# z's sum moved ahead of products, six low halves made on TensorE, fifteen units ahead of the expert blocks

## The chip, the cores and the metric

The kernel runs on one core of a Trainium2 chip. The metric is device time in microseconds of one execution, the median of several runs. The core has five engines with queues of their own that wait for each other by semaphores: TensorE (PE; its weight loads are PEld), VectorE (DVE), ScalarE (ACT), GpSimd (POOL) and SyncE (SP), which here only issues transfers.

## The reference

One layer of a vision tower for 8 images. A patch tokenizer of three levels gives 256 tokens of 192 features and a class token. Then a state space convolution over the 257 positions and a mixture of 8 experts, of which each row takes 2.

```python
h = _L0_tok_ref(x, ...)                       # three levels, interpolated, concatenated, @ Wf.T + bf
h = jnp.concatenate([cls_tok broadcast, h], axis=1)
h = h + _L0_attn_ref(_layernorm(h), ...)
h = h + _L0_ffn_ref(_layernorm(h), ...)
# attn: K = einsum('dn,dnl->dl', CB, exp(dA * l)).real ; y = irfft(rfft(u) * rfft(K))[:L]
# ffn:  probs = softmax(x @ w_gate); top 2, renormalised
#       h_e = gelu(x @ w_fc[e]); o_e = h_e @ w_proj[e]; sum of top_p * o_e
```

## The kernel before

Each engine's program is written out by hand, so an engine does its operations in the order of the text, and every wait stands where it is written. The stages:

- Tokens. TensorE makes the levels and fuses them: `zt` is the fused weight product per image, and `fused(0)`, `fused(1)` multiply it by the interpolation for positions 0 to 127 and 128 to 255. The rows 64 and up of `zt` are a sum on VectorE (L1022, L1026: "z's sum") of a shared part and PSUM. VectorE also makes four products (`part_done(k)`, L974) for the convolution's kernel, of which the table `xtab` is built. In between TensorE does `bounds`, bf16 products over pieces of the expert weights, from which a power of two scale for each weight is found (`scales`).
- Convolution. `transform(c)` (L1486) takes image pair c to frequencies, `products(c, f)` on VectorE multiplies by the kernel's `khat`, `inverse(c)` (L1530) takes it back. `second_stats(c)` adds it to `h` and makes the statistics of the second norm. `k0` are two rows of constants for the last position.
- Routing. Logits by small products and transposes (the last is L1521 at pair 3, `logits_back(3)`), then on VectorE the picks of the two best experts, the gates (with one Exp on ScalarE, `gexp_ready`), the ranks of rows in their expert (TensorE, L1586 and L1590), block and slot of each row, one-hot matrices `ohs`, `mvb` and their 34 small matmuls (L1598), and from these `idx`, the rows of each block. The normed rows with their gates go to `x_rows` in memory.
- Blocks. 40 blocks of 128 rows. `gather(i)` on GpSimd fetches the rows, `turn_rows` and `turned` transpose them, `up` is five f16 matmuls for each half (L1617), ScalarE does Gelu (L884, to `hs`), TensorE transposes (`turn_hidden`, L1640), ScalarE writes the f16 high half `hh` (L888), VectorE the low half `hl` (`hidden`, L1323), `down` multiplies by the projection (L1627 with `hh`, L1632 with both once `hl` is there), `output` scales by the gate, `scatter` adds to the output in memory.

Expert weights come as f32 and are used as pairs of f16, high and low. The work is cut into 24 units, three for each expert (two of w_fc: 128x768 values; one of w_proj: 128x1152). Of each unit ScalarE makes the high half (`high_parts`, L801), then VectorE the low half, the scaled weight minus the high half (`low_parts`, L1093), counted by `piece_high` and `piece_low`. A unit is loaded into one of three rooms, when the unit before it in this room has its low half. Units 0 to 10 are made ahead of the blocks, the others beside blocks 0 to 6, two a block:

```python
def gelu(i, par):
    act.wait_ge(fc_ps, i + 1)
    ... ACT.Gelu_apprx_tanh ...
    high_parts(*units_beside(i)[0:1])
    act.wait_ge(ht_ps, i + 1)
    ... hh ...
    high_parts(*units_beside(i)[1:2])
```

Before block i below 8 TensorE loads into a register which units the block's expert needs, and waits for them (`units_of_expert`, L1653); before block 8 it waits for all 24. `beside(n)` are n small products whose result nobody reads.

## Time and profile before

| | us |
|---|---|
| median of 3 runs (339.25 to 341.82) | 340.57 |
| the profiled execution | 338.73 |
| its span, first to last instruction | 336.9 |
| TensorE busy | 284.8 |
| VectorE busy | 227.9 |
| ScalarE busy | 176.0 |
| GpSimd busy | 174.5 |

All rows and stretches of time below are from the profiled execution, in us from the start of its span. Between the span and the execution's own time lie 1.8 us. The last logits are there at 136.5 us, block 0 begins at 159.7 us.

### The profile page before, as it was taken

How to read it: one execution, taken by the hardware profiler on the slowest of the kernel's cores; microseconds unless marked ns; L12 is line 12 of the kernel's file. 1: busy time of each engine (PE TensorE's matmuls, PEld its weight loads, DVE VectorE, ACT ScalarE, POOL GpSimd, SP SyncE). 2: the span in 40 equal slices, each digit the busy share in tenths (PEclk: the TensorE clock that was granted, in tenths of full speed). 3: DMA queues.
4: the chain of work that ended last, by engine and by line, in shares of the span. 5: the costliest groups of instructions: out<-in, count | busy, mean ns of one | idle time of the engine just before them, and what ended most of it. 6: DMA issues, size and time to landing. Idle time of an engine off the chain costs nothing.

```text
span 336.9 us, 7369 instructions
## 1 busy us (share of the span) xinstructions
PE 284.8 (85%) x2480; PEld 220.1 (65%) x2480; DVE 227.9 (68%) x518; ACT 176.0 (52%) x271; POOL 174.5 (52%) x149
## 2 busy tenths in 40 slices
PE   0295997999999998158799999999999999999960
PEld 0295756985555656048477788888877888887840
DVE  3899999657969976999799945544444554454430
ACT  4899973544242387820578744444444444444420
POOL 4777778321001335304347666666666667666431
PEclk9996569899999999656799999999999999999995
DMA  6968376500073312762995223232332223332200
GB/s 188 290 141 318 74 258 230 222 3 0 2 216 112 98 67 70 214 196 56 337 323 135 39 40 50 32 51 42 51 58 39 43 42 43 48 47 26 20 3 0
DMA packets 22960, 35.59 MB, mean 106 GB/s; under 512 B 5206, under 2 KB 16332, under 8 KB 22926
## 3 DMA queue, kind: packets, MB, share of 16 engines
q1 hardware_dynamic: 13262, 26.77, 25.1%
q0 software_dynamic: 8960, 7.25, 14.0%
q10 hardware_dynamic: 704, 1.10, 1.1%
q8 instruction: 23, 0.38, 0.5%
q14 instruction: 11, 0.09, 0.1%
HBM read 29.52 MB, written 7.16 MB: 109 GB/s over the span
## 4 chain that ended last, share of the span: by engine, by line
PE 68%; ACT 10%; DVE 10%; DMA 5%; issue 3%; SPq 1%; POOL 1%; POOLq 0%; DVEq 0%; ACTq 0%
PE ps L1617 20%; PE ps L1632 12%; PE ps L1640 8%; PE ps L1627 6%; PE ps L1530 5%; PE ps L1486 3%; ACT wroom L677 2%; ACT wroom L688 2%; PE ps L1421 2%; PE ps L1609 2%; DMA sroom<-a_imag 2%; DMA sroom<-x_rows,idx 2%; DMA stage<-w_proj 2%; PE ps L1374 1%; DVE wroom L1093 1%
## 5 line engine op out<-in xcount | busy, mean ns | idle before, releaser
L637 POOL DMA_INDIRECT out<-sroom,idx x40 | 64.2, 1606 | 53.2 <-DVE sroom L1316 33.7
L1617 PE MATMUL ps<-wroom,sroom 128*128 x400 | 73.2, 331 | 3.1 <-issue 2.4
L1323 DVE SCALAR_TENSOR_TENSOR sroom<-ps,wsc,sroom 128x768 f16<-128x768 f32 x40 | 40.7, 1017 | 37.6 <-ACT sroom L888 37.6
L888 ACT ACTIVATE sroom<-ps,wsc 128x768 f16<-128x768 f32 x40 | 36.0, 900 | 50.2 <-PE ps L1640 50.2
L628 POOL DMA_INDIRECT sroom<-x_rows,idx x40 | 45.4, 1134 | 29.8 <-DVE idx L1291 17.9
L884 ACT ACTIVATE sroom<-ps,wsc 128x768 f32<-128x768 f32 x40 | 36.0, 900 | 44.0 <-PE ps L1617 44.0
L1617 PEld LDWEIGHTS ps<-wroom,sroom 128*128 128x128 f16 x400 | 38.8, 99 | 26.9 <-issue 6.3
L1632 PE MATMUL ps<-wroom,sroom 128*128 x480 | 46.5, 247 | 0.2 <-DVE sroom L1323 0.2
L597 POOL DMA_INDIRECT sroom<-px,id_sb x32 | 37.5, 1170 | 9.8 <-issue 9.8
L1632 PEld LDWEIGHTS ps<-wroom,sroom 128*128 128x128 f16 x480 | 37.5, 98 | 3.1 <-issue 0.5
L604 POOL TENSOR_TENSOR rstd<-veps,mhalf 128x2 f32<-128x2 f32 (+3 forms) x11 | 9.6, 877 | 56.7 <-DVE veps L1014 56.7
L1316 DVE TENSOR_SCALAR sroom<-ps,gate 128x192 f32<-128x192 f32 x40 | 16.7, 418 | 31.0 <-PE ps L1632 29.3
L1640 PE MATMUL ps<-cst,sroom 128*128 128x128 f32 x240 | 32.7, 273 | 0.0
L1627 PE MATMUL ps<-wroom,sroom 128*128 x240 | 26.6, 246 | 1.1 <-ACT sroom L888 1.1
L1640 PEld LDWEIGHTS ps<-cst,sroom 128*128 128x128 f32 x240 | 26.4, 141 | 0.0
L1530 PE MATMUL ps<-sroom,inv_sb 128*128 128x384 f32 x64 | 21.7, 491 | 0.8 <-DVE hroom L1146 0.8
L1486 PE MATMUL ps<-uroom,fwd_sb 128*128 128x384 f32 x64 | 21.8, 491 | 0.1
L1363 PE MATMUL ps<-wroom,sroom 128*48 128x128 f32 x64 | 8.7, 302 | 15.0 <-DVE wroom L949 15.0
L1627 PEld LDWEIGHTS ps<-wroom,sroom 128*128 128x128 f16 x240 | 19.5, 98 | 1.6 <-issue 1.3
L1363 PEld LDWEIGHTS ps<-wroom,sroom 128*48 128x48 f32 x64 | 8.3, 137 | 15.2 <-issue 15.0
L1530 PEld LDWEIGHTS ps<-sroom,inv_sb 128*128 128x128 f32 x64 | 11.8, 190 | 9.3 <-issue 2.1
L1486 PEld LDWEIGHTS ps<-uroom,fwd_sb 128*128 128x128 f32 x64 | 11.9, 190 | 9.0 <-DVE wroom L1135 0.7
(275 smaller groups left out, 481.6 us busy)
## 6 DMA issues: line engine op xcount, KB each, us to landing
stage<-w_fc SPq DMA_DIRECT2D x5, 512.0 KB, 4.1
stage<-w_proj SPq DMA_DIRECT2D x5, 512.0 KB, 5.4
stage<-w_proj SPq DMA_DIRECT2D x4, 576.0 KB, 4.9
uroom<-w_fc SPq DMA_DIRECT2D x4, 512.0 KB, 6.9
uroom<-w_proj SPq DMA_DIRECT2D x4, 512.0 KB, 4.3
x_rows<-sroom SPq DMA_DIRECT2D x2, 800.0 KB
sroom<-w_fc SPq DMA_DIRECT2D x4, 384.0 KB, 4.8
sroom<-w_fc SPq DMA_DIRECT2D x8, 192.0 KB, 4.4
```

The lines of the kernel that those rows point to most:

```text
L597: nc.gpsimd.indirect_dma_start(raw0[:, half, g * B * 3:(g + 1) * B * 3], None, t["px0"], bass.IndirectOffsetOnAxis(ap=id0[:, half * GP + g ...
L628: nc.gpsimd.indirect_dma_start(xs[:, r, :], None, x_rows, bass.IndirectOffsetOnAxis(ap=idx[:, i:i + 1].bitcast(U32), axis=0), bounds_check ...
L637: nc.gpsimd.indirect_dma_start(out_rows, bass.IndirectOffsetOnAxis(ap=idx[:, i:i + 1].bitcast(U32), axis=0), o_sb[:, i % O_RING, :], None, ...
L884: nc.scalar.activation(hs[:, par].rearrange("p (k n) -> p k n", k=2), ps[:, 0:2, 0:H // 2], ACT.Gelu_apprx_tanh, scale=fc_back).then_inc(h ...
L888: nc.scalar.activation(hh[:, par].rearrange("p (k n) -> p k n", k=2), ps[:, 2:4, 0:H // 2], ACT.Copy, scale=h_scale).then_inc(hh_ready, 1)
L1323: v.scalar_tensor_tensor(out=hl[:, par].rearrange("p (k n) -> p k n", k=2), in0=ps[:, 2:4, 0:H // 2], scalar=h_scale, in1=hh[:, par].rearr ...
L1486: ins = mm(ps[:, 2 * f + k, 0:2 * D], lhsT=fwd[:, m, kt * P:(kt + 1) * P], rhs=u[:, m, 2 * c:2 * c + 2, :], start=m == 0, stop=m == 1)
L1530: ins = mm(ps[:, y_bank(c) + lt, 0:2 * D], lhsT=inv[:, kt, lt * P:(lt + 1) * P], rhs=yhat[:, kt, 2 * c:2 * c + 2, :], start=kt == 0, stop= ...
L1617: ins = mm(ps[:, half, 0:H // 2], lhsT=x3[:, par, x * P:(x + 1) * P], rhs=fc16[:, bass.ds(e * H + (w * N_FC + half * (H // 2)), H // 2)], ...
L1627: mm(ps[:, 5 + par, 0:D], lhsT=hh[:, par, k * P:(k + 1) * P], rhs=pj16[:, bass.ds(e * HT * D + (N_PJ + k * D), D)], start=k == 0, stop=False)
L1632: ins = mm(ps[:, 5 + par, 0:D], lhsT=hidden[:, par, k * P:(k + 1) * P], rhs=pj16[:, bass.ds(e * HT * D + k * D, D)], start=False, stop=k = ...
L1640: ins = nc.tensor.transpose(ps[:, 2 + k // 3, (k % 3) * P:(k % 3 + 1) * P], hs[:, par, k * P:(k + 1) * P], ident)
```

## The change

Seven edits:

1. VectorE does z's sum before the first two `part_done` products.
2. The two k0 products of TensorE move behind `transform(0)`, with a semaphore of their own and ScalarE's copy of k0 behind `first_norm(1)`.
3. VectorE does `second_stats(0)` before the low parts of units 0 to 2.
4. The low halves of units 3 to 8 are made on TensorE between the logits and the picks' matmuls: an f32 product of the unit with a scaled identity (made on VectorE after `scales`), minus an f16 product of the high half with -1 times the identity, 384 columns at a time into PSUM, which ScalarE copies out as f16 (`array_low`). Units 3 and 4 stand ahead of the ranks, 5 to 8 behind them. The 20 filling products ahead of the picks' matmuls go; those behind them write another bank.
5. ScalarE clears `xs` in place of VectorE.
6. 15 units are ready before the blocks (9 to 14 with low halves on VectorE, as it was), and the last nine beside blocks 0 to 5 in the split of `BESIDE`.
7. Rooms change. Unit 9 to 11's loads stand ahead of the writes of `x_rows` and wait for the base output to have been written, 12 to 14's stand right behind these writes, and 15 on wait until gather 1 has landed (`xs_in[1]`).

```diff
@@ -66,14 +66,15 @@
 UNITS = 3 * NE
-UNIT_ROOM = [0, 0, 1, 0, 2, 1, 0, 2]
-READY_UNITS = 11
+UNIT_ROOM = [0, 0, 1, 2, 0, 1, 2, 0]
+ARRAY_LOWS = range(3, 9)
+READY_UNITS = 15
+BESIDE = [(15, 16), (17,), (18, 19), (20,), (21, 22), (23,)]
 def units_beside(i):
-    first = READY_UNITS + 2 * i
-    return [n for n in (first, first + 1) if n < UNITS]
+    return BESIDE[i] if i < len(BESIDE) else ()
 assert D * N_FC // P == N_PJ == BOUND_PIECES * WC
@@ -384,6 +388,11 @@
             return pj16[:, at:at + HT * D], pj16[:, at + N_PJ:at + N_PJ + HT * D], w_scale[:, 1:2]
+        def low_banks(n):
+
+            at = 1 + 3 * (n % 2)
+            return ps[:, at:at + (2 if n % 3 < 2 else 3), 0:2 * D]
+
         def unit_in(n):
@@ -562,17 +572,19 @@
             sp.dma_start(out[:, NT, :], h_last[:, :]).then_inc(base_out, 16)
-            unit_loads_of(3, (0, 1))
+            sp.wait_ge(base_out, 48)
+            sp.wait_ge(x_ready, 2 * B)
+            unit_loads_of(3)
             rows = x_rows.rearrange("(b l) w -> l b w", b=B)
             sp.wait_ge(gates_ready, 1)
             sp.wait_ge(xlow_ready, B // 2 + 1)
             for lt in range(2):
                 sp.dma_start(rows[P * lt:P * lt + P], xr[:, B * lt:B * lt + B, :]).then_inc(x_out, 16)
             sp.dma_start(rows[NT], xr[0:B, 2 * B, :]).then_inc(x_out, 16)
-            unit_loads_of(3, (2,))
-            sp.wait_ge(base_out, 48)
             sp.sem_inc(landed, 1)
-            for e in range(4, NE):
+            unit_loads_of(4)
+            sp.wait_ge(xs_in[1], 16)
+            for e in range(5, NE):
                 unit_loads_of(e)
@@ -843,6 +854,8 @@
             first_norm(1)
+            act.wait_ge(k0_ps, 1)
+            nc.scalar.activation(k0[:, :, :].rearrange("p k d -> p (k d)"), ps[0:B, 6, 0:2 * D], ACT.Copy).then_inc(k0_ready, 1)
             act.wait_ge(u00_ps, 1)
@@ -870,13 +883,29 @@
             strips(3)
+            def array_low(*units):
+
+                for n in units:
+                    act.wait_ge(low_ps, n - ARRAY_LOWS[0] + 1)
+                    _, low, _ = unit_parts(n)
+                    banks = low_banks(n)
+                    nc.scalar.activation(low.rearrange("p (k n) -> p k n", n=2 * D), banks, ACT.Copy).then_inc(piece_low, 1)
+
             act.wait_ge(xlow_ready, B // 2)
             nc.scalar.activation(iota16, bc(C["iota_s"], 2, TILES), ACT.Copy).then_inc(iota_ready, 1)
-            high_parts(*range(6, 9))
-
+            act.wait_ge(piece_low, ARRAY_LOWS[0])
+            array_low(3)
+            high_parts(6)
+            array_low(4)
             act.wait_ge(gap_ready, 1)
             nc.scalar.activation(rs[:, 5], rs[:, 4], ACT.Exp).then_inc(gexp_ready, 1)
-            high_parts(9, 10)
+            high_parts(7, 8)
+            array_low(5, 6)
+            nc.scalar.activation(xs, bc(bc(C["ones"][:, 0], 1, XS_RING), 2, XW), ACT.Copy, scale=0.0).then_inc(xs_clear, 1)
+            array_low(7)
+            high_parts(9)
+            array_low(8)
+            high_parts(10, 11, 12, 13, 14)
             def gelu(i, par):
@@ -1016,8 +1045,6 @@
                 return n
-            part_done(0)
-            part_done(1)
             dve.wait_ge(zs_ps, 1)
@@ -1026,6 +1053,8 @@
                             bc(bc(z_shared[ROW0:P, :], 1, 2), 1, 4), ALU.add).then_inc(z_sb, 1)
+            part_done(0)
+            part_done(1)
             part_done(2)
@@ -1185,12 +1215,16 @@
             scales()
+            dve.wait_ge(scale_ready, 1)
+            for w in range(2):
+                own.inc(v.tensor_scalar(scaled_ident[:, w], ident, w_scale[:, w:w + 1], None, ALU.mult))
+            v.tensor_scalar(minus16, ident, -1.0, None, ALU.mult).then_inc(turns_ready, 1)
             mean_times_root(3, n3, nmr_ready)
             products(1, 0)
             products(1, 1)
             first_norm_last()
+            n0 = second_stats(0)
             low_parts(0, 1, 2)
-            n0 = second_stats(0)
             products(2, 0)
@@ -1206,10 +1240,7 @@
             pair_logits(2)
-            low_parts(3, 4)
             own.inc(v.memset(lg[:, 2 * B], 0.0))
-            v.memset(xs, 0.0).then_inc(xs_clear, 1)
-
             own.inc(v.tensor_copy(ids16, C["ids"]))
@@ -1324,13 +1355,16 @@
                                        op0=ALU.mult, op1=ALU.subtract).then_inc(hl_ready, 1)
-            low_parts(5, 6, 7)
+            dve.wait_ge(piece_low, ARRAY_LOWS[-1] + 1)
+            low_parts(9)
             turned(0, 0)
             gates(0)
-            low_parts(8, 9, 10)
+            low_parts(10, 11)
             turned(1, 1)
             gates(1)
+            low_parts(12, 13)
             hidden(0)
+            low_parts(14)
             low_parts(*units_beside(0)[0:1])
@@ -1467,10 +1501,8 @@
                 for b in range(2):
-                    mm(dst, lhsT=fwd_k[:, b, kt * P:(kt + 1) * P], rhs=kt_sb[:, :, b], start=b == 0, stop=b == 1)
-
-            mm(ps[0:B, 6, 0:D], lhsT=C["half0"], rhs=ytab[:, 0, :, 0], start=True, stop=True)
-            mm(ps[0:B, 6, D:2 * D], lhsT=C["ones"], rhs=sm[:, 13], start=True, stop=True).then_inc(khat_ps, 1)
+                    ins = mm(dst, lhsT=fwd_k[:, b, kt * P:(kt + 1) * P], rhs=kt_sb[:, :, b], start=b == 0, stop=b == 1)
+            ins.then_inc(khat_ps, 1)
             def transform(c):
@@ -1489,6 +1521,8 @@
             transform(0)
+            mm(ps[0:B, 6, 0:D], lhsT=C["half0"], rhs=ytab[:, 0, :, 0], start=True, stop=True)
+            mm(ps[0:B, 6, D:2 * D], lhsT=C["ones"], rhs=sm[:, 13], start=True, stop=True).then_inc(k0_ps, 1)
             pe.wait_ge(trace_ready, 1)
@@ -1582,6 +1616,24 @@
             logits_back(3)
+            def array_low(*units):
+
+                for n in units:
+                    pe.wait_ge(piece_high, n + 1)
+                    if n < ARRAY_LOWS[0] + 2:
+                        pe.wait_ge(lg_ready, B // 2)
+                    else:
+                        pe.wait_ge(piece_low, n - 1)
+                    high, _, _ = unit_parts(n)
+                    banks = low_banks(n)
+                    for k in range(2 if n % 3 < 2 else 3):
+                        part = slice(2 * D * k, 2 * D * k + 2 * D)
+                        mm(banks[:, k], lhsT=scaled_ident[:, n % 3 // 2], rhs=unit_buffer(n)[:, part], start=True, stop=False)
+                        ins = mm(banks[:, k], lhsT=minus16, rhs=high[:, part], start=False, stop=True)
+                    ins.then_inc(low_ps, 1)
+
+            pe.wait_ge(turns_ready, 1)
+            array_low(3, 4)
             pe.wait_ge(oh_ready, 1)
@@ -1590,15 +1642,14 @@
             ins.then_inc(rank_ps, 1)
-            pe.wait_ge(vec_own, marks["blocks"])
-            beside(20)
+            array_low(5, 6, 7, 8)
             for k in range(2 * TILES):
                 if k % TILES == 0:
                     pe.wait_ge(pick_ready, k // TILES + 1)
                 ins = mm(ps[:, 0, 0:NBLK], lhsT=ohs[:, k // TILES, :, k % TILES], rhs=mvb[:, k // TILES, :, k % TILES],
                          start=k == 0, stop=k == 2 * TILES - 1)
             ins.then_inc(slot_ps, 1)
-            beside(50)
+            beside(50, 7)
             def turn_rows(i):
@@ -1657,6 +1708,7 @@
             e_before = expert(0)
+            pe.wait_ge(piece_low, ARRAY_LOWS[-1] + 1)
             turn_rows(0)
```

On VectorE in the token stage, before; L974 are the products, L1022 and L1026 z's sum, L1034 the statistics:

```order
L999 TENSOR_TENSOR wroom<-wroom 128x1536 [waits vec_own]
L1001 TENSOR_TENSOR sroom<-sroom,wroom 128x192 [waits vec_own]
L974 TENSOR_TENSOR wroom<-wroom 128x1536 [waits xsin_ready,xenv_ready] x2
L1022 COPY sroom<-ps 64x192 [waits zs_ps]
L1026 TENSOR_TENSOR sroom<-ps,sroom 64x1536 [waits z_sb,z_ps,zs_sb]
L974 TENSOR_TENSOR wroom<-wroom 128x1536 [waits xsin_ready,xenv_ready] x2
L1034 BN_STATS stats<-hroom 128x6 [waits h_sb] x8
L1037 BN_AGGR mv<-stats 128x2 [waits vec_own]
```

and now, where they are L1003, L1049, L1053 and L1063:

```order
L1028 TENSOR_TENSOR wroom<-wroom 128x1536 [waits vec_own]
L1030 TENSOR_TENSOR sroom<-sroom,wroom 128x192 [waits vec_own]
L1049 COPY sroom<-ps 64x192 [waits zs_ps]
L1053 TENSOR_TENSOR sroom<-ps,sroom 64x1536 [waits z_sb,z_ps,zs_sb]
L1003 TENSOR_TENSOR wroom<-wroom 128x1536 [waits xsin_ready,xenv_ready] x4
L1063 BN_STATS stats<-hroom 128x6 [waits h_sb] x8
L1066 BN_AGGR mv<-stats 128x2 [waits vec_own]
```

The sum stands ahead of all four products.

On ScalarE in the routing, before; L801 is a high part, L878 the Exp, L884 Gelu, L888 `hh`:

```order
L874 ACTIVATE sroom<-cst 128x2176 [waits xlow_ready]
L801 ACTIVATE wroom<-uroom,wsc 128x768 [waits units_in3]
L801 ACTIVATE wroom<-uroom,wsc 128x768 [waits units_in4]
L801 ACTIVATE wroom<-uroom,wsc 128x1152 [waits units_in5]
L878 ACT_TABLE_LOAD
L878 ACTIVATE rs<-rs 128x17 [waits gap_ready]
L801 ACTIVATE wroom<-sroom,wsc 128x768 [waits units_in0]
L801 ACTIVATE wroom<-sroom,wsc 128x768 [waits units_in1]
L884 ACT_TABLE_LOAD
L884 ACTIVATE sroom<-ps,wsc 128x768 [waits fc_ps]
L801 ACTIVATE wroom<-stage,wsc 128x1152 [waits units_in2]
L888 ACTIVATE sroom<-ps,wsc 128x768 [waits ht_ps]
```

and now; L812 is a high part, L892 a low half copied out of PSUM, L901 the Exp, L913 Gelu, L917 `hh`:

```order
L895 ACTIVATE sroom<-cst 128x2176 [waits xlow_ready]
L892 ACTIVATE wroom<-ps 128x768 [waits low_ps,piece_low]
L812 ACTIVATE wroom<-uroom,wsc 128x768 [waits units_in3]
L892 ACTIVATE wroom<-ps 128x768 [waits low_ps]
L901 ACT_TABLE_LOAD
L901 ACTIVATE rs<-rs 128x17 [waits gap_ready]
L812 ACTIVATE wroom<-uroom,wsc 128x768 [waits units_in4]
L812 ACTIVATE wroom<-uroom,wsc 128x1152 [waits units_in5]
L892 ACTIVATE wroom<-ps 128x1152 [waits low_ps]
L892 ACTIVATE wroom<-ps 128x768 [waits low_ps]
L904 ACTIVATE sroom<-cst 128x1000
```

Exp has two copies, each waiting for TensorE, and one high part ahead of it, where it had three high parts.

On VectorE at the entry into the blocks, before, from `turned(1)`; L1301 is `turned`, L1323 `hidden`, L1316 `output`:

```order
L1301 COPY sroom<-ps 128x384 [waits bt_ps]
L1306 TENSOR_TENSOR gsel<-sroom 128x8
L1308 TENSOR_REDUCE gate<-gsel 128x1 [waits gate_seen]
L1323 SCALAR_TENSOR_TENSOR sroom<-ps,wsc,sroom 128x768 [waits hh_ready]
L1093 SCALAR_TENSOR_TENSOR wroom<-stage,wsc,wroom 128x1152 [waits piece_high]
L1301 COPY sroom<-ps 128x384 [waits bt_ps]
L1306 TENSOR_TENSOR gsel<-sroom 128x8
L1308 TENSOR_REDUCE gate<-gsel 128x1 [waits gate_seen]
L1093 SCALAR_TENSOR_TENSOR wroom<-hroom,wsc,wroom 128x768 [waits piece_high]
L1316 TENSOR_SCALAR sroom<-ps,gate 128x192 [waits pj_ps,gate_seen]
L1093 SCALAR_TENSOR_TENSOR wroom<-hroom,wsc,wroom 128x768 [waits piece_high]
L1323 SCALAR_TENSOR_TENSOR sroom<-ps,wsc,sroom 128x768 [waits hh_ready]
```

and now, from the low parts behind `gates(1)`; L1123 is a low part, L1332 `turned`, L1354 `hidden`, L1347 `output`:

```order
L1123 SCALAR_TENSOR_TENSOR wroom<-sroom,wsc,wroom 128x768 [waits piece_high] x2
L1354 SCALAR_TENSOR_TENSOR sroom<-ps,wsc,sroom 128x768 [waits hh_ready]
L1123 SCALAR_TENSOR_TENSOR wroom<-stage,wsc,wroom 128x1152 [waits piece_high]
L1123 SCALAR_TENSOR_TENSOR wroom<-uroom,wsc,wroom 128x768 [waits piece_high]
L1332 COPY sroom<-ps 128x384 [waits bt_ps]
L1337 TENSOR_TENSOR gsel<-sroom 128x8
L1339 TENSOR_REDUCE gate<-gsel 128x1 [waits gate_seen]
L1123 SCALAR_TENSOR_TENSOR wroom<-uroom,wsc,wroom 128x768 [waits piece_high]
L1347 TENSOR_SCALAR sroom<-ps,gate 128x192 [waits pj_ps,gate_seen]
L1123 SCALAR_TENSOR_TENSOR wroom<-uroom,wsc,wroom 128x1152 [waits piece_high]
L1354 SCALAR_TENSOR_TENSOR sroom<-ps,wsc,sroom 128x768 [waits hh_ready]
```

Between `hidden(0)` and `hidden(1)` there are four low parts, which were three.

## Rows read from the trace of the kernel before

**Rows 1.** Page, chain that ended last: shares of the span by engine.
```profile
PE 68%; ACT 10%; DVE 10%; DMA 5%; issue 3%; SPq 1%; POOL 1%; POOLq 0%; DVEq 0%; ACTq 0%
```

**Rows 2.** Timeline 51 to 71: start us, us, engine, line, operation, [idle before <-releaser].
```profile
51.51 1.44 ACT L716 ACTIVATE sroom<-ps 64x1536 f32<-64x1536 f32 x1 [2.24 <-PE ps L1432]
...
55.63 1.76 DVE L1026 TENSOR_TENSOR sroom<-ps,sroom 64x1536 f32<-64x1536 f32 x1
...
57.50 4.28 PE L1421 MATMUL ps<-sroom 128*128 128x192 f32 x16 [2.22 <-issue]
...
65.22 0.60 ACT L722 ACTIVATE hroom<-sroom 128x384 f32<-128x384 f32 x1 [1.34 <-DMA sroom<-px,id_sb]
...
69.63 1.03 PE L1461 MATMUL ps<-cst,wroom 128*32 128x32 f32 x96 [0.73 <-DVE wroom L1046]
...
70.59 2.57 PEld L1421 LDWEIGHTS ps<-sroom 128*128 128x128 f32 x16
```

**Rows 3.** Timeline, k0's product, a low part, the second inverse.
```profile
75.99 0.85 PE L1472 MATMUL ps<-wroom,cst 128*8 128x192 f32 x2
...
100.33 1.42 DVE L1093 SCALAR_TENSOR_TENSOR wroom<-stage,wsc,wroom 128x1152 f16<-128x1152 f32 x1 [0.76 <-ACT wroom L801]
...
102.83 1.53 PE L1530 MATMUL ps<-sroom,inv_sb 128*128 128x384 f32 x4 [0.83 <-DVE hroom L1146]
```

**Rows 4.** Timeline of the routing.
```profile
136.22 0.33 PE L1521 MATMUL ps<-cst,sroom 128*128 128x128 f32 x1
...
140.89 1.28 ACT L878 ACT_TABLE_LOAD   x1
...
142.56 0.22 ACT L878 ACTIVATE rs<-rs 128x17 f32<-128x17 f32 x1 [0.39 <-DVE rs L1234]
...
150.99 2.83 PE L1598 MATMUL ps<-sroom 128*128 128x40 f16 x34 [0.84 <-DVE sroom L1276]
...
154.43 0.20 DVE L1291 TENSOR_TENSOR idx<-ps,idx_f 128x40 int32<-128x40 f32 x1
```

**Rows 5.** Timeline (an f32 inverse) and page (ScalarE's copy for `hh`).
```profile
114.09 5.33 PE L1530 MATMUL ps<-sroom,inv_sb 128*128 128x384 f32 x16
...
L888 ACT ACTIVATE sroom<-ps,wsc 128x768 f16<-128x768 f32 x40 | 36.0, 900 | 50.2 <-PE ps L1640 50.2
```

**Rows 6.** Timeline and one window (columns in rows 8) of the entry into the blocks.
```profile
156.84 1.48 POOL L628 DMA_INDIRECT sroom<-x_rows,idx  x1 [0.30 <-issue]
...
159.72 1.80 PE L1617 MATMUL ps<-wroom,sroom 128*128 x10 [0.56 <-DVE sroom L1301]
...
164.86 1.02 DVE L1323 SCALAR_TENSOR_TENSOR sroom<-ps,wsc,sroom 128x768 f16<-128x768 f32 x1 [0.96 <-ACT sroom L888]
...
172.71 1.15 PE L1632 MATMUL ps<-wroom,sroom 128*128 x12
...
164.86:171.25 6.39, 6.25 (x43) 4.14 (x42) 5.20 (x9) 3.44 (x5) 0.24 (x1) 0.76 1.02 339
```

**Rows 7.** SyncE's issue of a load, its use on ScalarE; gathers of L628.
```profile
91.92 0.33 SPq L546 DMA_DIRECT2D sroom<-w_fc  x1
...
95.96 0.93 ACT L801 ACTIVATE wroom<-sroom,wsc 128x768 f16<-128x768 f32 x1 [2.38 <-DMA sroom<-w_fc]
...
DMA to landing us min/median/max: 2.2/2.7/7.4
```

**Rows 8.** Windows: stretch, length, busy us (count) per engine, PEclk, DMA share, GB/s.
```profile
137.00:137.50 0.50, 0.00 (x0) 0.00 (x0) 0.34 (x3) 0.50 (x1) 0.50 (x1) 0.73 1.02 316
...
152.00:154.00 2.00, 2.00 (x28) 2.00 (x27) 1.78 (x8) 0.00 (x0) 0.00 (x0) 0.50 0.00 0
```

**Rows 9.** Register loads of L1653; windows of blocks 3 to 7, 8 to 13.
```profile
L1653 PEldq TENSOR_LOAD <-blk_units x8: 298/320/490, 157.2 to 191.0; - x8
...
174.91:196.67 21.76, 20.36 (x185) 16.19 (x186) 19.04 (x34) 16.19 (x18) 15.51 (x10) 1.00 0.43 95
...
196.67:220.35 23.68, 23.68 (x225) 19.28 (x223) 11.60 (x31) 10.80 (x12) 15.81 (x12) 1.00 0.30 46
```

16 lines of the change are left out of this document (10 added, 6 removed).

## Prediction

> **What bounds the kernel now.** I read the page first. TensorE carries 68% of the chain that ended last, ScalarE and VectorE 10% each [rows 1]. An average over stages doesn't say what a step is worth, so I followed the chain in order of time and asked at each touched place which wait ends last. It is another in each: in the token stage TensorE stands idle for VectorE's z sum [rows 2]; between 77 and 136 us TensorE itself is the chain, with one hole of 0.83 us [rows 3]; in the routing (137 to 155 us) a string of small VectorE operations and one Exp of ScalarE; then the gathers; then 40 blocks of the MLP, in which TensorE is packed. The profiled execution took 338.73 us, 1.84 under the median of 340.57, so I work out a difference and take it from the median.
>
> **z's sum ahead of the x products.** The sum takes 1.76 us and starts at 55.63, behind two of the four products, though ScalarE's copy, its other condition, ends at 52.95. TensorE idles 2.22 us for it before fusing the first half at 57.50 [rows 2]. Moved ahead, it runs 53.0 to 54.8, the fusing starts at 55.3 when TensorE's own bound matmuls end, and since the hole is gone it may run at the second half's speed, 2.87 us for the same 16 records against 4.28. That is up to 3.6 us on TensorE, but not on the end: the second half needs a ScalarE copy at 65.22 which waits for a gather from memory [rows 2], and the change doesn't touch that. All that can follow is the 0.73 us by which the regrouping at 69.63 waits for VectorE. VectorE's products now end 0.8 us later (at 61.7), and TensorE, idle before them, may be at its lower clock in what follows. So 0.4 to 0.7; I take 0.5.
>
> **k0 after the first transform.** The two small products (the first took 0.85 us at 75.99 [rows 3]) move behind the transform. TensorE does the same work in either order. What can be had is that the first of VectorE's products is ready earlier, and a wait of about 0.15 us in the second transform goes. I take 0.15; ScalarE's copy of k0 and VectorE's wait for it fall in idle time.
>
> **Second statistics before three low parts.** TensorE's second inverse waits 0.83 us for VectorE, which is held by the low part that ends at 101.75 [rows 3]. The statistics go first now, so all 0.83 us are gained; TensorE is next, since everything else it needs lies earlier. The low parts hold the next products by no more than they held the statistics. The three tiny operations for the scaled identities (VectorE, after the scales) fall in slack of several us. So far 1.5 us (1.2 to 1.7), and it is carried to the last logits at 136.55 [rows 4].
>
> **Low halves on TensorE in the routing.** VectorE loses two low parts and a memset before it picks, and could begin some 1.9 us sooner. But the Exp of the gates stands between the picks and the rest of its string, and ScalarE gets work ahead of it. Before, Exp waited 0.39 us, for VectorE, and ran at 142.56 [rows 4]. Now (in times of before): the logits are copied at about 136.8; TensorE makes unit 3 as two f32 products of 384 columns and two f16 ones. The f32 ones cost 5.33/8 = 0.67 us [rows 5], the f16 ones 1.80/10 = 0.18 [rows 6]: 1.7 us a unit, so 138.6 and 140.3 for units 3 and 4. ScalarE copies unit 3 (0.90, as for `hh` [rows 5]) to 139.5, makes a high half (0.93 [rows 7]) to 140.4, copies unit 4 to 141.3, loads its table (1.28) to 142.6. Exp at 142.6: as before, to a tenth. The 1.9 us that VectorE gains are spent waiting for ScalarE. After that its string is as long as it was, and `idx` comes at 154.43 [rows 4], less only the 1.5 us.
> TensorE then makes units 5 to 8: 2 times 1.7 and 2 times 2.55 us, 8.5 in all, from about 142.4 to 150.9, just when the one-hot matrices are ready (its first sum ran at 150.99 [rows 4]). If it is at its lower clock for part of this, it is late by up to 2 us; the picks ran at the lower clock before and would now run faster, which pays for about 1.4. I take 0.2 us of loss.
> Unit 12's to 14's loads now stand in SyncE's queue right behind the writes of the rows, and the first gather waits for those. No DMA ran from 152 to 154 [rows 8], so the writes had at least 3 us before the gather at 155.4: nothing, and at most 1 us if they share their time with 1.3 MB of loads.
>
> **Entry into the blocks.** Here the loads of units 15 on are held until gather 1 has landed. Before, gather 1 was issued at 156.84 and block 1's rows were waited for; that wait goes. But block 0's ScalarE now makes unit 15's high half between its Gelu and `hh`, and that unit's load isn't issued before gather 1 has landed. In times of before: gather 1 lands at 156.84 + 2.7 (the median; 2.2 at least, 7.4 at most [rows 7]) = 159.5. The load takes 4.0 us (issue 91.92, use 95.96 [rows 7]): 163.7 with the semaphore. High half to 164.7, `hh` to 165.7; so VectorE's hidden(0) starts at 165.7 instead of 164.86 [rows 6].
> From there to hidden(1) VectorE was busy 5.20 of 6.39 us [rows 6]. It now has one low part more (15, of 1.0) and one is a projection unit (17, 1.41 in place of 1.0): 6.6 busy, 6.8 with gaps. So hidden(1) starts at 172.5 and ends 173.5; TensorE's second part of down(1), which began at 172.71 [rows 6], begins 0.8 us later in these times. The range of this loss is 0 (gather at 2.2 us, gaps closed) to 2.5 (a load of 5 us beside the other gathers).
>
> **Fifteen units ahead, nine beside blocks.** Blocks 3 to 7 took 21.76/5 = 4.35 us each, the six after them 23.68/6 = 3.95 [rows 9]. One would blame the units made beside them. But TensorE was idle for only 1.40 us of the five, always ahead of the up matmuls and with no engine waited for; the eight register loads of line 1653, 0.32 us each, stand there, one in each block below 8 [rows 9], and the change keeps them. VectorE and ScalarE get slack that nobody waits for: nothing.
>
> **The sum.** Gains 0.5 + 0.15 + 0.83 = 1.5; losses 0.2 in the routing and 0.8 at the entry: 0.5 us faster. 340.57 - 0.5 = 340.1 us; the profiled execution would be near 338.2.
>
> **A page weighed against the rows.** The load of unit 15 took 4.0 us by its row. The Trainium skill (DMA: Bandwidth & Descriptors, the section on the fixed cost) gives about 2.0 us plus bytes over 436 GB/s, by which 384 KB would land in some 2.9 us. By that rule the entry would lose nothing and the kernel would come out near 339.2; the row is from the same transfer in this kernel, and stands.
>
> **Rivals.** (A) *The entry isn't held.* If unit 15 lands before block 0's Gelu is through, only TensorE's turn of the hidden rows is left to wait for: up(0) ended at 161.52 [rows 6], Gelu, turn and `hh` take 0.9, 0.8 and 0.9, so hidden(0) starts at 164.1. VectorE reaches hidden(1) at 170.9 and ends 171.9, 0.8 us ahead of before; if it also finds gather 1's rows early and makes its low parts 12 and 13 while it waits, another 1.0. With the 1.5 of the front that is 3.3: 337.3. Against it: the load isn't issued before gather 1 has landed, which is 159.0 at the earliest. Chance 0.2.
> (B) *The clock in the routing: slower than before.* TensorE stood idle after the last logits, its granted clock fell inside the half microsecond from 137.0 and was 0.50, the lower level of 1.2 GHz, in the routing [rows 8]. If the new f32 products don't keep it at the upper one, units 3 and 4 cost 3.4 us each instead of 1.7, and Exp comes at 146.0, 3.4 us late, with all of VectorE's string behind it. Units 5 to 8 would take 17 us, and the picks' matmuls queue behind them on TensorE: from 145 to 162, against 153.8 for their end before. So 3.4 to 8 us are lost, less the 1.5 of the front and less some of the entry's wait: +2 to +6, and as the case's own time 344.5. It decides as soon as Exp is over 2 us late. For it: TensorE idles again for a microsecond between unit 4 and the ranks. Against it: the products that keep it busy are back to back right after the logits. Chance 0.18.
> (C) *The front gives nothing*, since the second half's fusing waits for its gather and the later stages are bound by other things, while the entry costs its 0.8 to 2.5: 341.3 to 343. Chance 0.1.
> The Trainium skill (TensorE: Matmul & The Clock Gate, what's actually happening) says that the throttled state is the default and activity releases it; by this rule B would need an idle TensorE, and the trace agrees that it fell while idle.
>
> **How the numbers follow.** Forecast 0.52, A 0.2, B 0.18, C 0.1. About 1% (3.4 us) is what a measurement of this kernel tells from no change. Faster than 337.2: half of A and more, since gains of the token stage that I cut to 0.5 may come whole (0.15), and the forecast's tail (0.04). Slower than 344.0: B's larger part (0.12) and late rows or loads (0.03). The range reaches into both, 336.9 to 344.2.
>
> **What would show it.** In the profile of after: fusing of the first half at 55.3 with no hole; no idle before the second inverse; the last logits at about 135.0; Exp not before 141; the clock through units 3 to 8 at its upper level; `idx` at about 153; unit 15's high half waiting for a DMA between Gelu and `hh` of block 0; the spacing of blocks 3 to 7 still near 4.4. I am wrong if Exp comes earlier, if TensorE is at half clock in the routing, or if blocks 2 to 7 shorten.

## The result, and the profile after

| | before | after |
|---|---|---|
| median, us | 338.72 (18 runs) | 335.81 (18 runs) |
| lowest to highest | 337.26 to 341.82 | 333.02 to 337.85 |
| profiled execution | 338.73 | 334.90 |
| its span | 336.9 | 333.1 |

The ratio of after to before, of their means, is 0.9897, 95% interval 0.9872 to 0.9923: 3.5 us faster (2.6 to 4.3); the medians lie 2.9 us apart. The forecast was 0.5 us, 340.1 with a range from 336.9; the measured 335.81 lies below it. The median of before was 340.57 with three runs and is 338.72 with 18, so 1.85 of the 4.3 us between forecast and result lie in the base, and the other 2.4 in the steps.

I cut both executions at the same five starts of instructions. "Head end" is VectorE's last step ahead of z's sum (51.36 before, 50.20 after).

| stretch | before | after | change | forecast |
|---|---|---|---|---|
| start to head end | 51.36 | 50.20 | -1.16 | 0 |
| to the second half's fusing | 19.23 | 17.99 | -1.24 | -0.5 |
| to the gates' Exp | 71.97 | 70.53 | -1.44 | -0.98 |
| to the issue of gather 0 | 12.88 | 12.71 | -0.17 | +0.2 |
| to the end | 181.46 | 181.67 | +0.21 | +0.8 |

The first stretch has the same code in both. Over the profiles of this study it ends between 50.2 and 51.6 us whatever the kernel, so its 1.16 is no part of the effect.

**Token stage.** After's timeline (start, duration, engine, line, operation, idle time before it) against [rows 2]:

```profile
51.14 1.76 DVE L1053 TENSOR_TENSOR sroom<-ps,sroom 64x1536 f32<-64x1536 f32 x1
53.01 4.52 PE L1455 MATMUL ps<-sroom 128*128 128x192 f32 x16 [1.91 <-issue]
59.15 1.37 POOL L609 DMA_INDIRECT sroom<-px,id_sb  x1 [0.30 <-issue]
59.80 2.83 PE L1483 MATMUL ps<-wroom 128*32 128x128 f32 x96 [1.36 <-issue]
63.61 0.60 ACT L734 ACTIVATE hroom<-sroom 128x384 f32<-128x384 f32 x1 [3.98 <-DMA sroom<-px,id_sb]
64.35 1.92 PE L1441 MATMUL ps<-cst,hroom 128*48 128x128 f32 x16 [1.72 <-ACT hroom L734]
67.23 1.03 PE L1495 MATMUL ps<-cst,wroom 128*32 128x32 f32 x96
68.19 2.87 PE L1455 MATMUL ps<-sroom 128*128 128x192 f32 x16
```

The sum comes first and the first half's fusing starts 2.81 us after the head's end, not 6.14. It isn't free of its hole, for the sum ends at 52.90 and TensorE is ready before it, and it ran at the slow rate (4.52). TensorE's products over VectorE's four `part_done` results (L1483) start 9.60 us after the head's end, 0.1 us after the last of these results; before it was 11.49. The regrouping (67.23) waits for VectorE no more; TensorE now stands 1.72 us for ScalarE's copy of the gathered tokens, for which it stood 0.29 before:

```profile
62.85 2.83 PE L1449 MATMUL ps<-wroom 128*32 128x128 f32 x96
65.97 1.92 PE L1407 MATMUL ps<-cst,hroom 128*48 128x128 f32 x16 [0.29 <-ACT hroom L722]
```

GpSimd, 1% of the chain of waits before [rows 1], now has 13%. Its last gather (59.15) was issued 8.95 us after the head's end in both profiles, and the copy came 13.41 us after it, 13.86 before. So the 1.24 us that this profile shows are mostly the 0.73 us at the regrouping and 0.46 us by which the products behind the copy start sooner.

```profile
PE 65%; POOL 13%; issue 6%; DMA 6%; DVE 5%; ACT 3%; POOLq 0%; DVEq 0%; SPq 0%; ACTq 0%
```

(The prediction gives 2.87 us for the second half's 16 products, while the row in [rows 2] is that of their weight loads, 2.57. The products themselves have 2.87 in both profiles.)

**Convolution.** Against [rows 3]: k0's products stand behind the first transform, and the second inverse has no idle time.

```profile
78.74 0.85 PE L1524 MATMUL ps<-wroom,cst 128*8 128x192 f32 x2
...
99.06 5.32 PE L1564 MATMUL ps<-sroom,inv_sb 128*128 128x384 f32 x16
```

**Routing.** Against [rows 4]: unit 3's first products, ScalarE's string, the Exp, VectorE's wait for it, `idx`.

```profile
132.39 0.33 PE L1555 MATMUL ps<-cst,sroom 128*128 128x128 f32 x1
133.09 0.88 PE L1631 MATMUL ps<-sroom 128*128 128x384 f32 x2 [0.37 <-DVE lg L1191]
135.04 0.81 ACT L892 ACTIVATE wroom<-ps 128x768 f16<-128x768 f32 x1 [0.80 <-PE ps L1632]
135.75 0.93 ACT L812 ACTIVATE wroom<-uroom,wsc 128x768 f16<-128x768 f32 x1
136.59 0.81 ACT L892 ACTIVATE wroom<-ps 128x768 f16<-128x768 f32 x1
137.42 1.28 ACT L901 ACT_TABLE_LOAD   x1
138.72 0.22 ACT L901 ACTIVATE rs<-rs 128x17 f32<-128x17 f32 x1
138.97 0.17 DVE L1270 TENSOR_SCALAR rs<-rs 128x17 f32<-128x17 f32 x1 [1.61 <-ACT rs L901]
150.41 0.20 DVE L1322 TENSOR_TENSOR idx<-ps,idx_f 128x40 int32<-128x40 f32 x1
```

From the last logits to Exp it is 6.33 us, 6.34 before. The time that VectorE no longer spends on low halves comes back as its wait of 1.61 us. By stretch (length, busy time of PE, PEld, DVE, ACT, POOL, granted clock, DMA share, GB/s) the clock was 0.50 from 138 us on before (first line) and is 1.00 to 148 us now:

```profile
138.00:148.00 10.00, 1.51 (x20) 1.43 (x21) 8.95 (x40) 7.30 (x9) 0.00 (x0) 0.50 0.50 154
132.00:138.00 6.00, 4.63 (x31) 2.59 (x32) 4.31 (x16) 5.12 (x6) 0.28 (x1) 1.00 0.47 128
138.00:148.00 10.00, 9.45 (x53) 5.56 (x50) 8.43 (x25) 8.73 (x11) 0.00 (x0) 1.00 1.04 305
148.00:152.00 4.00, 4.00 (x47) 4.00 (x45) 3.65 (x14) 2.50 (x3) 0.57 (x1) 0.61 1.02 290
171.18:192.94 21.76, 20.50 (x186) 16.27 (x187) 15.82 (x31) 13.38 (x15) 14.00 (x10) 1.00 0.32 53
```

**Entry and blocks.** Against [rows 6]: issue of unit 15's load, its high half in block 0, VectorE's first `hidden`. The last stretch above is blocks 3 to 7, 21.76 us as in [rows 9].

```profile
155.59 0.33 SPq L556 DMA_DIRECT2D uroom<-w_fc  x1
159.57 0.94 ACT L812 ACTIVATE wroom<-uroom,wsc 128x768 f16<-128x768 f32 x1 [1.32 <-DMA uroom<-w_fc]
161.32 1.02 DVE L1354 SCALAR_TENSOR_TENSOR sroom<-ps,wsc,sroom 128x768 f16<-128x768 f32 x1 [1.05 <-ACT sroom L917]
```

The load took 4.0 us from issue to use, as its row said it would.

### The profile page after: what moved, and what is told of

Same layout as the page of the kernel before. It is cut to its first block, busy times and chain, and to the rows that moved or that the text cites. A ratio compares the mean times of both kernels' runs of the same rounds, so it can differ in the third digit from the quotient of the medians.

```text
span 333.1 us, 7428 instructions
## 1 busy us (share of the span) xinstructions
PE 288.6 (87%) x2502; PEld 221.3 (66%) x2502; DVE 221.0 (66%) x514; ACT 182.8 (55%) x278; POOL 170.6 (51%) x149
## 4 chain that ended last, share of the span: by engine, by line
PE 65%; POOL 13%; issue 6%; DMA 6%; DVE 5%; ACT 3%; POOLq 0%; DVEq 0%; SPq 0%; ACTq 0%
PE ps L1668 18%; PE ps L1683 11%; POOL sroom L609 10%; PE ps L1691 7%; PE ps L1564 6%; PE ps L1518 6%; PE ps L1678 6%; POOL sroom L604 2%; PE ps L1660 2%; DMA out<-sroom,idx 2%; DMA sroom<-px,id_sb 1%; DMA uroom<-w_fc 1%; DMA id_sb<-id 1%; DVE wroom L1123 1%; PE ps L1649 1%
## 5 line engine op out<-in xcount | busy, mean ns | idle before, releaser
L1668 PE MATMUL ps<-wroom,sroom 128*128 x400 | 71.6, 326 | 3.7 <-issue 1.7
L1354 DVE SCALAR_TENSOR_TENSOR sroom<-ps,wsc,sroom 128x768 f16<-128x768 f32 x40 | 40.7, 1016 | 39.2 <-ACT sroom L917 39.2
L917 ACT ACTIVATE sroom<-ps,wsc 128x768 f16<-128x768 f32 x40 | 36.0, 900 | 50.2 <-PE ps L1691 50.2
L640 POOL DMA_INDIRECT sroom<-x_rows,idx x40 | 42.8, 1069 | 31.0 <-DVE idx L1322 19.1
L913 ACT ACTIVATE sroom<-ps,wsc 128x768 f32<-128x768 f32 x40 | 36.0, 901 | 30.2 <-PE ps L1668 30.2
L1683 PE MATMUL ps<-wroom,sroom 128*128 x480 | 46.5, 247 | 0.2
L609 POOL DMA_INDIRECT sroom<-px,id_sb x32 | 36.3, 1134 | 9.8 <-issue 9.8
L1347 DVE TENSOR_SCALAR sroom<-ps,gate 128x192 f32<-128x192 f32 x40 | 16.7, 417 | 33.4 <-PE ps L1683 30.6
L616 POOL TENSOR_TENSOR rstd<-veps,mhalf 128x2 f32<-128x2 f32 (+3 forms) x11 | 10.4, 944 | 53.2 <-DVE veps L1043 53.2
L1678 PE MATMUL ps<-wroom,sroom 128*128 x240 | 26.6, 246 | 1.1 <-ACT sroom L917 1.1
L1397 PE MATMUL ps<-wroom,sroom 128*48 128x128 f32 x64 | 9.9, 329 | 13.8 <-DVE wroom L978 13.8
L1397 PEld LDWEIGHTS ps<-wroom,sroom 128*48 128x48 f32 x64 | 9.3, 151 | 14.2 <-issue 13.8
```

The lines of the kernel that those rows point to most:

```text
L609: nc.gpsimd.indirect_dma_start(raw0[:, half, g * B * 3:(g + 1) * B * 3], None, t["px0"], bass.IndirectOffsetOnAxis(ap=id0[:, half * GP + g ...
L640: nc.gpsimd.indirect_dma_start(xs[:, r, :], None, x_rows, bass.IndirectOffsetOnAxis(ap=idx[:, i:i + 1].bitcast(U32), axis=0), bounds_check ...
L913: nc.scalar.activation(hs[:, par].rearrange("p (k n) -> p k n", k=2), ps[:, 0:2, 0:H // 2], ACT.Gelu_apprx_tanh, scale=fc_back).then_inc(h ...
L917: nc.scalar.activation(hh[:, par].rearrange("p (k n) -> p k n", k=2), ps[:, 2:4, 0:H // 2], ACT.Copy, scale=h_scale).then_inc(hh_ready, 1)
L1354: v.scalar_tensor_tensor(out=hl[:, par].rearrange("p (k n) -> p k n", k=2), in0=ps[:, 2:4, 0:H // 2], scalar=h_scale, in1=hh[:, par].rearr ...
L1668: ins = mm(ps[:, half, 0:H // 2], lhsT=x3[:, par, x * P:(x + 1) * P], rhs=fc16[:, bass.ds(e * H + (w * N_FC + half * (H // 2)), H // 2)], ...
```

## The experiments

All ratios are to the kernel before, run in the same session. Stretches are named as in the table above; "fusing" is head end to the second half's fusing.

### The front, part by part

```diff
+            part_done(0)        # behind z's sum, not ahead of it
+            part_done(1)
```

> The kernel before with one edit: VectorE makes z's sum ahead of the x products. Theory T (the gain of the change adds up from its front, and the token stage gives more than the 0.5 us that I forecast, as in the trace of after, where it gave 1.2 us more than the stages ahead of it): 1.2 us faster, 0.4%, and the second half's regrouping waits no more for VectorE. Rival F (my forecast): 0.5 us faster. Rival N (the token stage gives nothing of its own; after's earlier token stage came from loads that landed earlier in that run): 0 +- 0.3 us.

Measured: 0.9954 (0.993 to 0.9979), 1.5 us. Fusing 18.67 us. The gates' Exp comes 0.23 later behind it than before, because the second inverse now waits longer for VectorE's statistics:

```profile
102.14 2.17 PE L1530 MATMUL ps<-sroom,inv_sb 128*128 128x384 f32 x6 [1.07 <-DVE hroom L1146]
```

So this edit gives part of its gain back at a wait that another edit of the change takes away. T's 1.2 us and F's 0.5 (the interval begins at 0.7) are told apart; the regrouping waits for VectorE no more, as T said.

```diff
-            low_parts(0, 1, 2)
             n0 = second_stats(0)
+            low_parts(0, 1, 2)
```

> The kernel before with one edit: the second statistics ahead of the three low parts that stood before them. Theory T and my forecast: 0.8 to 1.0 us faster (0.3%), no idle time of TensorE ahead of the second inverse. Rival N: the wait comes back at the next place where VectorE is due (the products behind the second inverse), 0 +- 0.3 us.

Measured: 0.9976 (0.9959 to 0.9993), 0.8 us. The second inverse starts at 101.95 with no idle time, fusing to Exp is 70.90 us, 1.07 less. Rival N falls.

```diff
             transform(0)
+            mm(ps[0:B, 6, 0:D], lhsT=C["half0"], rhs=ytab[:, 0, :, 0], start=True, stop=True)
+            mm(ps[0:B, 6, D:2 * D], lhsT=C["ones"], rhs=sm[:, 13], start=True, stop=True).then_inc(k0_ps, 1)
```

> The kernel before with one edit: k0's two products behind the first transform. Theory T (the trace of the run with the whole front has the gates' Exp 0.36 us nearer to the second half's fusing than the trace with the statistics alone): 0.3 to 0.4 us faster, 0.1%, seen as a shorter stretch between the second transform and the product behind it. Rival F (my forecast): 0.15 us. Rival N: 0. The ratio can hardly tell these three apart, the trace can.

Measured: 0.9976 (0.9952 to 1.0). Fusing to Exp 71.69 us, 0.28 less. The second transform runs in 5.43 us, as the first does, where it took 5.78. The ratio can't price this edit, the trace does.

```diff
-            part_done(0), part_done(1) ahead of z's sum; k0 ahead of transform(0); low_parts(0, 1, 2) ahead of second_stats(0)
+            all three behind
```

> The kernel before with all three front edits: z's sum first, k0 behind the first transform, statistics ahead of the low parts; units, routing and loads as before. Theory T: 1.2 + 0.3 + 0.9 = 2.4 us faster, which is most of the whole change (2.9 to 3.5 us). Rival F (my forecast of the front): 1.5 us. Rival R (the gain lies in the routing and its clock): under 1 us.

Measured: 0.99 (0.9863 to 0.9937), 3.4 us: the size of the whole change. Fusing 17.63 us, then 70.54 to Exp. My forecast of 1.5 for the front and rival R fall; T has the place right, and its 2.4 us lie in the interval (2.1 to 4.6).

```diff
 after, with the edits of the three runs above taken back:
+            part_done(0), part_done(1) ahead of z's sum; k0 ahead of transform(0); low_parts(0, 1, 2) ahead of second_stats(0)
```

> The kernel after with the three front edits undone: fifteen units ahead, the low halves of units 3 to 8 on TensorE in the routing, and the held loads stay. Theory T: against before 0.2 us slower to 0.5 us faster, so within 0.2%. Rival F (my forecast of routing and entry): 1.0 us slower. Rival R (the gain lies in the routing, where the granted clock was 1.00 from 132 to 148 us in after's trace): 2 us faster or more.

Measured: 1.0022 (1.0001 to 1.0043), 0.7 us slower than before. Routing, units ahead and held loads alone are a small loss, near the 1.0 that I had forecast for them. T's bound of 0.2% is just missed, and R falls.

### What z's sum does

```diff
 after:
+            part_done(0)        # ahead of z's sum again
+            part_done(1)
```

> The kernel after with z's sum put back behind two of the x products; all else as after. Theory T (in the traces so far the stretch from VectorE's last step of the head to the second half's fusing is 19.2 to 20.4 us with the sum behind, and 16.2 to 19.1 with it ahead, 1.8 us in the mean): 1.5 to 2.0 us slower than after, so 0.9945 to 0.996 of before, and the stretch near 19.5 us. Rival F (my forecast of the stage, 0.5 us): 0.991 of before. With the sum behind, the last gather of the token stage should be issued 9.65 us after the gather that is issued beside the last products of the head, and 8.0 us with it ahead.

Measured: 0.9989 (0.9961 to 1.0017), 3.1 us over after's 0.9897, more than T's 1.5 to 2.0; from interval to interval it is 1.3 us at least. Fusing took 20.40 us, with the clock at 0.50 from 58 to 62 us, and the regrouping waited 1.19 us for VectorE. This edit carries the change. GpSimd's last gather was issued 9.64 us after the one beside the head's last product, as before. The rows of before:

```profile
50.66 1.49 POOL L597 DMA_INDIRECT sroom<-px,id_sb  x1 [0.30 <-issue]
52.45 1.91 POOL L597 DMA_INDIRECT sroom<-px,id_sb  x1 [0.30 <-issue]
54.66 1.36 POOL L597 DMA_INDIRECT sroom<-px,id_sb  x1 [0.30 <-issue]
56.33 0.94 POOL L597 DMA_INDIRECT sroom<-px,id_sb  x1 [0.31 <-issue]
57.58 2.42 POOL L597 DMA_INDIRECT sroom<-px,id_sb  x1 [0.30 <-issue]
60.31 1.36 POOL L597 DMA_INDIRECT sroom<-px,id_sb  x1 [0.30 <-issue]
```

And those of the run with z's sum alone:

```profile
50.30 1.49 POOL L597 DMA_INDIRECT sroom<-px,id_sb  x1 [0.30 <-issue]
52.09 0.94 POOL L597 DMA_INDIRECT sroom<-px,id_sb  x1 [0.31 <-issue]
53.34 0.95 POOL L597 DMA_INDIRECT sroom<-px,id_sb  x1 [0.30 <-issue]
54.59 2.50 POOL L597 DMA_INDIRECT sroom<-px,id_sb  x1 [0.30 <-issue]
...
59.07 1.36 POOL L597 DMA_INDIRECT sroom<-px,id_sb  x1 [0.30 <-issue]
```

The issue of one gather takes 0.94 or 0.95 us when VectorE is idle or makes z's sum, which reads PSUM, and 1.36 to 2.5 beside its f32 products from SBUF to SBUF. Earlier in before's trace, from 20 to 41 us, 17 gathers took 0.94 or 0.95 us each beside VectorE operations of the same 128x1536 values that had an operand in PSUM. From the start of the first of the six to the start of the last it is 9.65 us in before, 8.77 in this run, where VectorE stood idle for 0.82 us ahead of the sum, and 8.0 in the run of the whole front. The Trainium skill (SBUF — State Buffer, "SBUF: two separate sides") says that VectorE and GpSimd share a pair of ports under an exclusive lock, which VectorE takes for operations with two SBUF inputs when the GpSimd operation reads SBUF. The trace agrees as far as it goes: a gather reads its indices from SBUF (`id_sb`), z's sum has one input in PSUM, and its gathers are the short ones.

The kernel after is an exception. The same six issues take 8.0 us there too, but a seventh gather (59.15) follows them, so its last issue is as late behind the head as before's.

```diff
                 for g in range(GP):
+                    if half == 1 and g == GP - 2:
+                        pool.wait_ge(xtab_ready, 3)
```

> The kernel after with the last two gathers of the token stage held until VectorE's third x product is through, which is 2.2 us later; nothing else is changed and VectorE has the same work in the same order. Theory G (z's sum ahead pays because GpSimd issues these gathers sooner while VectorE reads from PSUM): the second half's fusing waits for the gather and comes 1.3 to 2 us later than in after, 0.995 of before. Rival P (it pays because TensorE gets its operands sooner; the gathers had time to spare): 0 to 0.6 us later, and TensorE doesn't wait for ScalarE's copy of the gathered tokens, 0.990 to 0.991 of before.

Measured: 0.9936 (0.9908 to 0.9965), 1.3 us over after, though the intervals overlap. The trace, with the stage's last two gathers held:

```profile
58.49 2.21 POOL L611 DMA_INDIRECT sroom<-px,id_sb  x1 [1.12 <-DVE wroom L1005]
61.01 0.94 POOL L611 DMA_INDIRECT sroom<-px,id_sb  x1 [0.30 <-issue]
...
64.61 1.92 PE L1443 MATMUL ps<-cst,hroom 128*48 128x128 f32 x16 [1.79 <-ACT hroom L736]
```

TensorE waits 1.79 us for the gathered tokens, at a granted clock of 1.00 throughout the stage, and fusing takes 18.04 us. That is only 0.05 more than in after's profile, for the last gather, though issued 1.66 us later behind the head than after's, landed as early (copy at 13.47 and 13.41 us). Against after the run decides little. The telling comparison is the run without the load hold (below): same work in this stage, clock 1.00 as well, the last gather issued 7.29 us after the head's end and not 10.61, and TensorE waits for VectorE's last product only:

```profile
60.55 2.83 PE L1482 MATMUL ps<-wroom 128*32 128x128 f32 x96 [3.04 <-issue]
63.31 1.95 PE L1440 MATMUL ps<-cst,hroom 128*48 128x128 f32 x16
```

It took 16.23 us. So of the 3.0 us between it and before (whose clock had its dip in this stage), 1.8 are lost again when the gathers come late and 1.2 aren't. G and P are both in part right: the stage ends by the later of TensorE's own row of products and the gathers, and z's sum moved both. How far the earlier issue of the gathers makes them land earlier isn't shown: the copy came 2.9 to 5.8 us after the last issue. In ten of the eleven other profiles with the sum ahead TensorE doesn't wait for the copy; after's is the one where it does.

The five profiled kernels with the sum behind took 19.2 to 20.4 us for fusing, 19.80 in the mean; these eleven 16.2 to 19.1, 17.70 in the mean. The difference is 2.1 us, and the two groups don't overlap. A part of it is the clock's: in all five the dip to the lower level lay on the first half's fusing, whose 16 products took 4.28 to 5.46 us, against 2.82 to 2.84 in nine of the eleven. No run here separates that part.

### Routing and entry

```diff
             array_low(3)
-            high_parts(6)
-            array_low(4)
             act.wait_ge(gap_ready, 1)
             nc.scalar.activation(rs[:, 5], rs[:, 4], ACT.Exp).then_inc(gexp_ready, 1)
+            array_low(4)
+            high_parts(6)
```

> The kernel after, with the gates' Exp on ScalarE ahead of the copy of unit 4 and of unit 6's high half. Theory T (in after VectorE waits 1.61 us for ScalarE's Exp, as I forecast that ScalarE bounds this place): Exp about 1.6 us earlier, idx 1.0 to 1.6 us earlier, as much faster at the end. Rival P (TensorE is next: its products of units 5 to 8 end just when the picks' sums are due, and they can't start earlier): idx 0.2 to 0.6 us earlier, the end by no more.

Measured: 0.9922 (0.9892 to 0.9952), no better than after. Exp came 1.56 us sooner (fusing to Exp 68.97), but the way from Exp to gather 0 grew from 12.71 to 13.58. TensorE's products for units 5 to 8 now end at 148.1, and the picks' products follow them without a gap; in after they waited 0.55 us for VectorE. Rival P: TensorE is next, 0.7 us remain at the issue of gather 0. These were lost too: gather 0 was used 4.6 us after its issue, in after 3.2.

```diff
-            sp.wait_ge(xs_in[1], 16)
```

> The kernel after without the hold: SyncE doesn't wait for gather 1 before it issues the loads of units 15 on. Theory T (in after, block 0's ScalarE waits 1.32 us for unit 15's load, which was issued at 155.59 us behind gather 1, and hh and hidden(0) behind it): the load is issued about 1.2 to 2.5 us earlier and that wait goes, 0.7 to 1.3 us faster than after, if the loads don't slow the gathers. Rival H (the loads compete with the gathers of the first rows, and these are on the path): 0.5 to 2 us slower than after.

Measured: 1.0061 (1.0038 to 1.0084), 5.5 us slower than after by the ratios. The first turn of rows:

```profile
158.02 0.48 PE L1659 MATMUL ps<-ident,sroom 128*128 128x128 f16 x3 [5.01 <-DMA sroom<-x_rows,idx]
```

Gather 0 was issued at 150.44 and used 7.6 us later. The stretches from 150 us show why:

```profile
150.00:154.00 4.00, 3.01 (x39) 2.83 (x37) 1.98 (x5) 2.64 (x3) 2.95 (x3) 0.80 1.03 288
154.00:158.00 4.00, 0.00 (x0) 0.01 (x1) 0.00 (x0) 1.46 (x2) 2.21 (x3) 0.63 1.01 317
```

The DMA engines are full with units' loads until 158 us. In after the same two stretches have shares of 0.66 and 0.52. Rival H, and larger than it said: fifteen units ahead need the hold.

```diff
-            sp.wait_ge(xs_in[1], 16)
+            sp.wait_ge(xs_in[0], 16)
```

> The kernel after, with the loads of units 15 on held until gather 0 has landed, in place of gather 1. Theory T (the hold protects the first gather, which without it landed 7.6 us after its issue instead of 3.2; the second gather has time to spare, and unit 15's load is waited for 1.3 us in block 0): 0.5 to 1.3 us faster than after. Rival H (each gather in flight is slowed by a load that is issued ahead of it): gathers 1 and 2 land 1 to 2 us later and the end is 0.5 us later or unmoved.

Measured: 0.9909 (0.988 to 0.9937), as after. The third Gelu comes 16.1 us after the issue of gather 0, 0.8 sooner than in after, and the fourth 5.58 us behind it instead of 4.71, which gives it back.

```diff
-                high_parts(*units_beside(i)[0:1])
+                high_parts(*units_beside(i)[0:1 if i else 0])
...
-                high_parts(*units_beside(i)[1:2])
+                high_parts(*units_beside(i)[1 if i else 0:2])
```

> The kernel after, with block 0's ScalarE making unit 15's high half behind hh and not ahead of it. Theory T (the wait of 1.32 us for unit 15's load holds hh and through it VectorE): hidden(0) about 1.9 to 2.2 us earlier, and hidden(1) and the end 0.7 to 1.3 us earlier. Rival K (hh isn't what block 1 and 2 wait for; it's the units, which come no earlier): 0 +- 0.3 us. The sum of both edits can't be more than the gain of one.

Measured: 0.9888 (0.9854 to 0.9922), as after. Rival K: `hh` of block 0 isn't what sets the entry.

### Units ahead and the register loads

```diff
-                    pe.wait_ge(piece_low, pe.value_load(blk_units[0:1, i:i + 1], min_val=3, max_val=UNITS))
+                    pe.wait_ge(piece_low, 3 * i + 3)
```

> The kernel after, with the eight register loads of TensorE in blocks 0 to 7 gone: it waits for the units by a constant, three per block, which is what the table holds at least, since each expert has at least one block of its own. Theory T (blocks 3 to 7 took 4.35 us each and those after them 3.95 because of a register load of 0.32 us each on TensorE, as I argued in the prediction): blocks 3 to 7 at 4.0 us, 1.8 to 2.6 us faster in all. Rival U (the units made beside these blocks, or the wait for them, set their spacing): the spacing stays at 4.3, 0 +- 0.3 us.

Measured: 0.9856 (0.9834 to 0.9878), 1.4 us better than after. The starts of `up` in blocks 4 and 8:

```profile
176.16 1.79 PE L1668 MATMUL ps<-wroom,sroom 128*128 x10
...
192.25 1.79 PE L1668 MATMUL ps<-wroom,sroom 128*128 x10
```

These blocks are 4.0 us apart in place of 4.35. The step on the register loads holds. The sum is under T's: block 3's Gelu comes 5.34 us after block 2's, 4.71 in after, so part of it is lost again there. The trace says at what:

```profile
166.75 1.25 ACT L812 ACTIVATE wroom<-uroom,wsc 128x1152 f16<-128x1152 f32 x1 [0.95 <-DMA uroom<-w_proj]
168.04 1.42 DVE L1123 SCALAR_TENSOR_TENSOR wroom<-uroom,wsc,wroom 128x1152 f16<-128x1152 f32 x1 [1.22 <-ACT wroom L812]
170.53 1.19 PE L1683 MATMUL ps<-wroom,sroom 128*128 x12 [0.69 <-DVE sroom L1354]
```

ScalarE waits for unit 17's load, VectorE's low part of it waits for ScalarE, and TensorE for the `hidden` behind that low part.

```diff
 the whole front, on the kernel before, and:
+                    pe.wait_ge(piece_low, 3 * i + 3)
```

> The kernel before with the three front edits, and with the constant waits of TensorE in place of the eight register loads; eleven units ready ahead of the blocks, as before. Theory T (the register loads alone set the spacing of blocks 3 to 7, the units made beside the blocks don't): blocks 3 to 7 at 4.0 us, and 1.4 us faster than the front alone (which was 0.9900 of before), so 0.986. Rival U (with the register loads gone, the units beside the blocks are next, and having fifteen of them ready pays only then): blocks 3 to 7 at 4.2 to 4.4 us, 0 to 0.7 us faster than the front alone.

Measured: 0.9939 (0.9907 to 0.9971), not faster than the front alone. Block 7 starts after

```profile
189.76 1.80 PE L1620 MATMUL ps<-wroom,sroom 128*128 x10 [2.01 <-DVE wroom L1096]
```

a wait for a low half, and from `up` of block 3 to `up` of block 8 it takes 24.5 us, against 20.0 in the run above with fifteen ahead. Rival U, as to the gain; its blocks were to take 4.2 to 4.4 us each and took 4.9. Fifteen units ahead are worth nothing in after, as forecast, but 4.5 us in these blocks as soon as the register loads are gone. Of these the entry takes back 2.7, since block 3 starts 20.2 us after the issue of gather 0 with fifteen ahead and 17.5 here, so that 1.9 us are left at the end (180.5 against 182.4 us from that issue).

```diff
+            sp.wait_ge(xs_in[0], 16)
+                    pe.wait_ge(piece_low, 3 * i + 3)
```

> The kernel after with both: the loads held until gather 0 has landed, and constant waits in place of the register loads. If T holds for the hold, the edits add up: 0.5 to 1.3 us faster than with the constant waits alone (0.9856 of before), so 0.982 to 0.984. If not: 0.985 to 0.987.

Measured: 0.9831 (0.9798 to 0.9864), median 333.28: by its ratio the fastest kernel here, 2.5 us under after's 335.81. That the earlier hold adds to the constant waits isn't shown; the intervals overlap.

```diff
 the kernel of the run above, and:
+                high_parts(*units_beside(i)[0:1 if i else 0])
...
+                high_parts(*units_beside(i)[1 if i else 0:2])
```

> The fastest kernel so far (loads held until gather 0 has landed, constant waits in place of the register loads, 0.9831 of before) with unit 15's high half behind hh in block 0. That edit alone was 0.9888 against 0.9897 for after, no difference that shows. Theory K (the units' loads set the first three blocks, not hh of block 0): 0.982 to 0.985. Rival L: with the loads earlier, hh is what holds block 0: 0.980 or less.

Measured: 0.9844 (0.9807 to 0.988), the same again. Theory K.

## Why the prediction was wrong

- **z's sum: the step that failed.** I wrote of the second half that it needs a copy which waits for a gather, "and the change doesn't touch that", and that all that can follow is the 0.73 us of [rows 2]. Both halves of this were wrong. The copy was hardly what held TensorE: it stood 0.29 us for it before, and not at all in the four other profiles with the sum behind. What held it was its own row of products, which the edit brings forward by 1.9 us (L1449 at 11.49, L1483 at 9.60 us after the head's end). And the change does touch the gathers, since GpSimd's issue takes longer or shorter by what VectorE does beside it: in most kernels with the sum ahead the last was issued 1.65 us sooner. The floor that I had put under the stage (a regrouping 17.5 us after the head's end) was passed, down to 15.2. The wait of 0.73 was also of one profile; the four others had 1.19 to 1.29. The term was 0.5 and is 2.1 by the profiles, 1.5 alone, 3.1 (1.3 at least) in its place in the change. In after's own profile, where a seventh gather came late, only 1.24 of it shows. How the 2.1 divide between TensorE's row, the gathers and the clock is open.
- **Statistics**: right in mechanism, 0.83 forecast, 1.07 measured. **k0**: 0.15 forecast, 0.28 measured. I had summed the three as independent; z's sum alone loses 0.23 us at the very wait that the statistics remove.
- **Routing**: right up to Exp, which is as far behind the logits as before while VectorE waits for it. Behind it the 0.2 us of loss came out as 0.17 of gain, and by luck: neither of its terms came. Units 5 to 8 weren't late (TensorE waited 0.55 us for VectorE behind them), and the picks' products, forecast 1.4 us shorter at the upper clock, took 2.83 us before and after.
- **The signs**: I had written that Exp wouldn't come before 141 and that I am wrong if it does; it came at 138.72. Of the 3.84 us, 1.16 lie ahead of the first edit and the rest is the front. The spacing of the blocks, unit 15's wait and the second inverse came as written.
- **Entry**: right in mechanism (unit 15's load 4.0 us, the high half behind it, `hidden` after that). The fit that the prediction took from the Trainium skill (DMA: Bandwidth & Descriptors, "Anatomy of one DMA — SWDGE (gpsimd) path") is one of transfers issued by GpSimd, and this load is SyncE's; its 2.9 us didn't come. The 0.8 us that I took for the loss were 0.2 in the profile of after and 0.9 in the mean: 182.1 us from gather 0 to the end in the four kernels with after's units and hold (after, without the front, without z's sum, late gathers), 181.2 in the five with before's.
- **Fifteen ahead**: right, nothing, and for the reason given, the register loads.
- **Rivals**: B did not come; the clock stayed at its upper level through units 3 to 8. A's gain came in size (3.3 us), but not by its mechanism: the entry was held. C is refuted by the front alone, 3.4 us.
- **The base**: three runs put before 1.85 us above its later median. As a share the forecast was 0.15%, against 1.03% measured, so the miss doesn't hang on the base.

With the measured terms (the first and the last from the means of several kernels, the others from after's profile): -2.1 for the token stage, -1.4 to Exp, -0.2 to the gather, +0.9 after it, 2.8 us in all, inside the interval of 2.6 to 4.3. How much of the rest is the clock is open: in runs of the same kernel it changes more than this.

## What to carry to other kernels

A wait that ends on a transfer isn't a floor until one has asked how much of it is left when the waiting engine comes sooner, who issues the transfer, and what slows that engine; here the issue of GpSimd's gathers hung on VectorE's operands. Before an edit is costed at one wait, follow it to the next wait for the same engine, since single gains of a few tenths there aren't independent. Work that is made ahead may be worth nothing until a smaller cost, here eight register loads, is taken from the path it was meant to clear; try the two together.

## What the runs showed of the hardware

- The issue of an indirect gather on GpSimd took 0.94 us beside an idle VectorE or one that reads PSUM, 1.36 to 2.5 beside f32 operations from SBUF to SBUF.
- With the same code, TensorE's granted clock in the token stage differs from run to run. The dip to the lower level lay at 54 to 58 us in after (0.66 in the mean) and at 62 to 66 (0.50) in the run with Exp first, and fusing took 17.99 and 19.05 us; in the run without the hold there was none, and it took 16.23. With the sum ahead, a dip on the first half's fusing cost nothing, as TensorE waits for VectorE behind it: the last run above had it there and took 16.20. What makes it fall isn't shown. Over after's 18 runs the time falls with the mean clock, from 337.85 us at 0.943 to 333.02 at 0.971.
- Loads in flight ahead of a gather delay it by 4.4 us: 7.6 us from issue to use without the hold, 3.2 with it in after, 3.1 to 4.6 in the other kernels with it.
